# Unread fp32 products in four TensorE waits of the first mixer's scan

**Profile.** One profiled execution on the slowest core, in us unless ns is written; L12 is line 12 of the kernel. 1 busy time (PEld: TensorE's weight loads), 2 busy tenths in 40 slices (PEclk: granted clock), 3 DMA queues, 4 the chain that ended last, 5 costly groups with the idle time before them and its releaser, 6 DMA issues. The chain is left out here.

```text
span 957.1 us, 19158 instructions
## 1 busy us (share of the span) xinstructions
PE 660.8 (69%) x6868; PEld 506.6 (53%) x6876; DVE 646.3 (68%) x1830; ACT 340.9 (36%) x782; POOL 373.4 (39%) x513
## 2 busy tenths in 40 slices
PE   1677787777866656899999883156787723595674
PEld 1266555555545535778777782144565612364443
DVE  3763788887867582877777743855546647894895
ACT  1654111111221344666666531212134413451331
POOL 1450344444440554355655046427426630030231
PEclk9879656665569595999999998567789965897996
DMA  2000000000000400120000234344375432000000
GB/s 53 1 1 9 5 2 2 3 2 3 3 2 2 75 0 6 34 84 10 8 6 14 67 120 132 72 78 135 101 194 162 122 113 57 0 1 1 5 22 16
DMA packets 66288, 41.24 MB, mean 43 GB/s; under 512 B 11889, under 2 KB 64193, under 8 KB 66209
## 3 DMA queue, kind: packets, MB, share of 16 engines
q1 hardware_dynamic: 62432, 32.43, 13.7%
q0 software_dynamic: 3776, 7.78, 2.3%
HBM read 26.72 MB, written 13.47 MB: 42 GB/s over the span
## 5 line engine op out<-in xcount | busy, mean ns | idle before, releaser
L1733 ACT ACTIVATE l1a_weights<-l1a_score,l1a_low_top 128x128 f32<-128x128 f32 (+1 forms) x256 | 90.2, 425 | 37.8 <-DVE l1a_low_top L1765 34.0
L1765 DVE TENSOR_REDUCE l1a_low_top<-l1a_score 128x2 f32<-128x512 f32 (+1 forms) x96 | 66.1, 688 | 53.3 <-PE l1a_score L1642 33.2
L1597 POOL TENSOR_TENSOR l1a_q_of<-l1a_q_rows,l_quad_of 128x1024 fp32r<-128x1024 f32 x32 | 59.8, 1893 | 38.1 <-ACT l1a_q_rows L1722 38.1
L1788 DVE COPY l1a_weightsT<-l1a_flip 128x512 f32<-128x512 f32 x96 | 65.3, 680 | 0.9 <-PE l1a_flip L1677 0.8
L1639 PE MATMUL l1a_score<-l1a_k_rows,l1a_q_of 128*128 128x128 f32 (+1 forms) x256 | 53.4, 314 | 17.9 <-ACT l1a_weights L1733 10.3
L1277 POOL DMA_INDIRECT l_done<-l2e_done,l2r_rows x47 | 45.1, 959 | 45.1 <-DVE l2e_done L2480 44.5
L1677 PE MATMUL l1a_flip<-eye,l1a_weights 128*128 128x128 f32 x384 | 59.5, 279 | 0.8 <-DVE l1a_weightsT L1788 0.2
L1639 PEld LDWEIGHTS l1a_score<-l1a_k_rows,l1a_q_of 128*128 128x128 f32 x256 | 38.6, 202 | 32.9 <-ACT l1a_weights L1733 20.4
L1677 PEld LDWEIGHTS l1a_flip<-eye,l1a_weights 128*128 128x128 f32 x384 | 47.5, 145 | 3.1 <-issue 0.8
L827 POOL TENSOR_TENSOR l0s_shared<-l0s_own,l0s_grown 128x512 f32<-128x512 f32 x16 | 18.1, 1133 | 76.1 <-ACT l0s_grown L817 76.1
L1260 POOL DMA_INDIRECT l_rows<-l2r_sent,l2r_slot x32 | 31.2, 975 | 28.4 <-DVE l2r_slot L1244 15.9
(11 more groups left out here) (528 smaller groups left out, 1941.4 us busy)
## 6 DMA issues: line engine op xcount, KB each, us to landing
l2e_wgu<-in_l_wgu SPq DMA_DIRECT2D x47, 128.0 KB, 2.1
l1e_w<-in_l_w SPq DMA_DIRECT2D x46, 128.0 KB, 2.6
l_rows<-l2r_rows SPq DMA_DIRECT2D x1, 3055.0 KB, 17.5
l2e_wd<-in_l_wd SPq DMA_DIRECT2D x47, 64.0 KB, 2.0
l2r_rows<-l_rows SPq DMA_DIRECT2D x3, 780.0 KB, 7.3
l2e_mixed<-l_done SPq DMA_DIRECT2D x8, 256.0 KB, 4.7
l_rows<-l1r_rows SPq DMA_DIRECT2D x1, 1483.5 KB, 11.0
l1r_rows<-l_rows SPq DMA_DIRECT2D x3, 387.0 KB, 4.6
```

The costliest lines, as they stand in the source:

```text
L1597: nc.gpsimd.tensor_tensor(q_of[i][:, 4 * g:4 * g + 4, :], rep(q_rows[:, g, :], 1, 4), rep(lat.quad_of[:, 0, 0:4], 2, L), ALU.mult).then_in ...
L1733: last = nc.scalar.activation(weights[s % 2][:, n * width:(n + 1) * width], score[s % 2][:, n * width:(n + 1) * width], ACT.Exp, bias=low_ ...
L1765: nc.vector.tensor_reduce(low_top[:, s % 2, 0:len(heads)], score[s % 2][:, :].rearrange("p (h k) -> p h k", k=key_tiles * P), AX.X, ALU.ma ...
L1788: nc.vector.tensor_copy(weightsT[s % 4][:, :], flip[s % 2][:, :]).then_inc(moved, 1)
```

**Old kernel.**

| what | value |
|---|---|
| time, median of 3 | 962.73 us (960.28 to 967.69) |
| profiled execution: time, span | 958.79 us, 957.1 us |
| granted TensorE clock, whole span | 0.797 |
| stretch 100 to 284 us (the scan) | PE busy 141.54, VectorE busy 145.01 of 184.00 us; granted clock 0.61 |
| granted clock around two chunks | 0.50 from 171 to 187, 1.00 from 188 to 194, 0.50 from 194 to 206 |
| start of w_here's mask, in a stretch at clock 0.50 | 235.96 and 248.16 us |
| TensorE's idle at half clock, ahead of w_here's scores, own's adds, out's adds, w_old's scores | 0.55, none, 0.18, 0.64 us |
| the two transposes of `l0s_own_ps` (L777) | one record each, mean 0.449 us |
| grown_ps (L783) | two records for one product of 512 columns |

**Reference program.**

```python
def attn(q, k, v):
    s = jnp.einsum('bqhd,bkhd->bhqk', q, k) / jnp.sqrt(jnp.asarray(q.shape[-1], q.dtype))
    p = jax.nn.softmax(s, axis=-1)
    return jnp.einsum('bhqk,bkhd->bqhd', p, v)
...
def step(carry, xs):
    W_in, W_out = carry
    q_t, k_t, v_t, lr_t = xs
    k_h = jax.nn.softmax(jnp.einsum('blhd,bDhd->blhD', k_t, W_in), axis=-1) * lr_t[..., 1:]
    q_h = jax.nn.softmax(jnp.einsum('blhd,bDhd->blhD', q_t, W_in), axis=-1)
    qk = jnp.einsum('bqhD,bkhD->bhqk', q_h, k_h) * mask
    o_t = jnp.einsum('bqhD,bDhd->bqhd', q_h, W_out) + jnp.einsum('bhqk,bkhd->bqhd', qk, v_t)
    W_out = W_out + jnp.einsum('bnhD,bnhd->bDhd', k_h, v_t)
    lr_in = lr_t[:, :1, :, 0:1]
    lr_out = lr_t[:, :1, :, 1:2]
    for _ in range(2):
        g_out = -attn(W_in, k_t, v_t)
        g_in = -attn(W_out, v_t, k_t)
        W_in = W_in - lr_in * g_in
        W_out = W_out - lr_out * g_out
    return ((W_in, W_out), o_t)
_, o = lax.scan(step, (W_in0, W_out0), (qc, kc, vc, lrc))
```

**Patch.** A helper `fill(count)` makes `count` fp32 products of 128 columns into `grown_ps`, which nobody reads before the real product of the chunk overwrites it. It is called in four places of TensorE's loop: 3 products ahead of the wait for `here_ready` (after a wait for `grown_kept`, which frees the PSUM tile), 4 ahead of `ready["own"]`, 3 ahead of `ready["out"]`, 3 ahead of `old_ready`. The first chunk has no first fill.

```diff
+                def fill(count):
+
+                    for _ in range(count):
+                        nc.tensor.matmul(grown_ps[:, 0:P], core.eye[:, :], core.xnT[:, 0:P], start=True, stop=True)
+
                 def give_results(c):
...
                 for c in range(NCK):
                     if c:
+                        pe.wait_ge(grown_kept, c)
+                        fill(3)
                         pe.wait_ge(here_ready, c)
                         pe.wait_ge(turned_kept, c)
                     by_token(score_ps["own"][:, 0:SET], here(c), K, c)
...
                     if c:
                         give_results(c - 1)
+                    fill(4)
                     pe.wait_ge(ready["own"], c + 1)
                     last = add(OLD, 2, fast.v_toks, c, both(own[c % 2][:, 0, :, :].rearrange("p (g h) i -> p g (h i)", g=2)))
+                    fill(3)
                     pe.wait_ge(ready["out"], c + 1)
...
                     last.then_inc(out_summed, 1)
+                    fill(3)
                     pe.wait_ge(old_ready, c + 1)
```

**After the run.** The edit cost 2.4% of the run time.

The changed kernel takes 985.31 us (median of 10 runs, 982.72 to 987.40) against 961.45 us for the kernel before, measured with it: a ratio of 1.0242, 95% interval 1.0218 to 1.0265. It is 23.9 us slower; 954.5 was forecast. The profiled execution has a span of 980.4 us against 957.1.

A forecast was written before the change was run, and what follows sets the result against it. A strict TensorE-VectorE ring, mostly VectorE, was taken to bound the scan. A held clock saves 0.57 x 15 = 8.6 us, less about 1.5 for the first fill, plus about 1 behind: 962.7 - 8 = 954.5 us, range 948 to 966.

The forecast's parts named there:

- nearly fit its waits: TensorE's scan loop: fills of 0.72, 0.96, 0.72, 0.72 us at full clock against idle of 0.55, 0.92, 0.64, 1.50.
- The step that failed: TensorE in the scan: busy about 80% of a chunk, its clock was expected to stay at full speed.
- The way to slower that the prediction named: Scan: clock still falls in a third of chunks, 4.7 us more each, about 980 us; slower given 0.13.
- 11.34 us: Scan chunk at held full clock: 0.86 us off the 12.20 of a chunk wholly at half clock.
- the 0.1 to 0.2 at which all the fills together were put: Scan: the fill itself costs at most 0.1 to 0.2 us a chunk at full clock.
- The size of a product: One fill product on TensorE is two records: about 0.48 us at half clock, an estimated 0.24 at full.
- the gain that a held clock brings: Scan: a chunk falls from 11.91 to 11.34 us, 0.57 x 15 = 8.6 us.
- the scores behind the second mask: TensorE in the scan: scores after each mask answer about 0.2 us sooner at full clock, twice a chunk.
- The 1 us of gain in the stage behind the scan: Stage after the scan: it starts at full clock, gaining about 1 us.

**Why the prediction was wrong.**

The forecast was 954.5 us, a gain, on the ground that thirteen products a chunk would hold TensorE's clock at full speed through the scan and nearly fit its waits. The kernel became 23.9 us slower.

**The main cause is that the clock still falls, and that the fills then stand in the chain.** The changed kernel leaves one wait unfilled, 1.53 us of idle TensorE ahead of the adds of the third softmax. In the scan the granted clock goes to 0.50 seven times, each time within 2 us behind such a stretch, though not behind each one. At half clock a fill of four takes 2.08 us and one of three 1.65 (1.16 and 0.94 at full), against 0 to 0.64 us of idle in those waits, and the chunk takes 13.9 or 16.5 us instead of 12.1. With five more products put into just that wait, behind the 512-column product, and all else left, the clock stays at 1.00, every chunk but the first takes 12.1 us, and the time falls from 985.3 to 965.3 us. That is 20.0 of the 23.9 us, by adding work (the kernel before took 961.5 us beside the first and 962.9 beside the second). The 20.2 us that the mean chunk gives (13.50 to 12.06 us, 14 times) agree. Those five products close the stretch to 0.41 us and also raise TensorE's busy share of a chunk from 81 to 90%; which of the two holds the clock is not shown.

**The step that failed** is that TensorE's clock would stay at full speed ("I expect it to stay at full speed"). It was read from TensorE's busy share over a whole chunk, forecast at about 80% and measured at 81% in a chunk at full clock; at that share the clock did not hold. Of the 2.3 us left idle 1.53 were in one piece, and that piece could be seen: it stands in the trace of before, 0.43 us at half clock, where the 512-column product hid it, and it had to grow once that product ran at full speed (1.02 instead of 1.92 us). The way to slower that the prediction named was the right one: 4.7 us more for a chunk at half clock were forecast, 16.54 - 12.11 = 4.4 measured for the worst. It was given 13 in 100 and counted for a third of the chunks, where seven of the fourteen were longer by 1.8 or 4.4 us.

**The second cause was not in the sum at all.** At full clock a chunk was forecast at 11.34 us and took 12.11. VectorE's predicated copy, a step of the quantisation, went from 0.30 to 1.06 us. At full clock the 512-column product ends sooner, and ScalarE copies it out sooner. GpSimd's product over 128 x 512, which waited for that copy in the kernel before, then waits in most chunks only for VectorE's shares of the third softmax, and starts 0.2 us ahead of the predicated copy instead of 0.1 us behind it. The predicated copy then ends 0.16 to 0.17 us behind GpSimd's end. In the kernel before, with no fill, a ScalarE copy cut to half its columns gave a predicated copy of 1.10 us, a chunk at half clock of 12.46 instead of 12.20 us, and 968.4 against 962.9 us, some of which may lie with a clock lower over the scan (0.52 against 0.60); in the changed kernel, GpSimd's product held back until the mask into `w_here` gave 0.30 us and 978.4 instead of 985.3 us. So it is GpSimd's product starting first that makes the copy long, and not the fills. The Trainium skill, SBUF — State Buffer, under "SBUF: two separate sides", says that VectorE and GpSimd share one pair of ports as an exclusive lock (for VectorE's instructions in a 2-port mode, or with two inputs in SBUF against a GpSimd one that reads SBUF), and that the one which starts first holds it for its whole instruction. These traces agree where GpSimd comes first: its product takes 1.07 to 1.13 us, and VectorE's 0.30 us become 1.06. In the other order they do not show a full block: 0.2 us of the copy is left when GpSimd's product starts, and the product takes 1.14 us, 0.07 more than its shortest.

Where the clock is held and every fill is in place, the kernel takes 965.3 us with this collision (the five more products behind the 512-column one) and 961.7 without it (the five ahead of it, so that GpSimd starts later), against 962.9 for the kernel before; a chunk takes 12.12 and 11.71 us. Without it the gain that was expected still does not come, for another term is then in the way.

**The first fill, the one ahead of `w_here`'s scores, costs 0.25 us a chunk, a little over the 0.1 to 0.2 at which all the fills together were put, but it hid.** In the changed kernel it costs nothing at full clock, as the longer copy delays VectorE's mask into `w_here` by more than the fill lasts. With the clock held and the copy at 0.30 us those scores start 0.73 us behind the mask's start instead of 0.48: 0.25 us. With one product in that first fill instead of three, a chunk went from 11.71 to 11.46 us and the kernel from 961.7 to 954.5 us (3.5 us of this by the chunks).

**What held.** The size of a product, roughly: one more adds 0.22 us at full clock (1.16 - 0.94) and 0.43 at half (2.08 - 1.65), against 0.24 and 0.48 forecast, and a whole fill is 0.2 us longer than its products so counted. Also most of the gain that a held clock brings. The 11.34 us for a chunk were 0.1 us too low, as the scores behind the second mask are answered 0.1 and not 0.2 us sooner. The 1 us of gain in the stage behind the scan did not show (685.8 and 685.2 us to the end). With the last wait filled, the first fill cut to one product and no collision, a chunk takes 11.46 us and the kernel 954.5 us, ratio 0.9927 (0.9900 to 0.9955) to the kernel before. That this is the forecast number is partly chance, as its terms were not all right and another kernel reached it; but the gain of a held clock is real, and this change did not reach it.

Left open is why the clock falls behind some of the 1.53 us stretches and not behind others: in the changed kernel five of twelve passed without it, and with GpSimd's product held back the clock stayed at 1.00 from 147 to 184 us, past two of them.

**What to carry to other kernels.**

Filling waits to hold TensorE's clock pays only if it holds: work out the idle stretches as they will be at full speed, the longest one first, for a product that hides a wait at half clock will uncover it at full. A fill that fits its wait at full clock took nearly twice as long at half (2.08 against 1.16 us), so a nearly filled loop can be worse than one without fills (985.3 against 961.5 us), and the cure can be more filler (965.3 us). Ask too which other engines start sooner when TensorE is quicker: here GpSimd moved by a few tenths of a microsecond and its product made a copy of VectorE 0.76 us longer in each chunk.

**What the runs showed of the hardware that was not expected.**

- A predicated copy of 128 x 128 on VectorE takes 0.30 us if it starts 0.1 us ahead of a GpSimd product of 128 x 512, and 1.05 to 1.14 us if it starts 0.1 to 0.23 us behind it. The reductions and masks of VectorE that run beside the same product show no such thing (the mask into `w_here` 0.41 to 0.42 us in all the kernels).
- TensorE's granted clock fell to 0.50 behind idle stretches of only 1.53 us, in a loop in which no other idle stretch of the engine at full clock was over 0.61 us, and it held at 1.00 over 180 us where that stretch was 0.41 us.
